# Attention products with v split into tiles of 128 tokens and dealt out 1, 2, 3, 2 over four steps

**Profiler page.** The page is one execution under the profiler, slowest core; times in us unless marked ns, Lnnn a source line. Parts: engine busy times, 40 slices in busy tenths (PEclk is TensorE's granted clock), DMA queues, the critical chain, the costliest instruction groups (busy, mean ns, idle before and its releaser), DMA issues.

```text
span 117.7 us, 2649 instructions
## 1 busy us (share of the span) xinstructions
PE 109.5 (93%) x960; PEld 82.9 (70%) x960; DVE 91.5 (78%) x194; ACT 73.4 (62%) x161; POOL 51.2 (44%) x105
## 2 busy tenths in 40 slices
PE   5988899999999999999999999999999999999920
PEld 5945555765565455555555778999999999999910
DVE  6499999788879898898755177776986899956672
ACT  0967587697989898998867645346564435546200
POOL 7852173549997765959111000222542206322211
PEclk9999999999999999999999999999999999999995
DMA  1847799000000000000000000000000000100001
GB/s 34 246 165 251 194 408 398 9 0 0 0 6 6 0 0 6 0 0 6 0 0 0 0 6 0 0 0 0 0 6 0 3 3 6 45 0 0 6 0 45
DMA packets 2877, 5.43 MB, mean 46 GB/s; under 512 B 432, under 2 KB 2224, under 8 KB 2480
## 3 DMA queue, kind: packets, MB, share of 16 engines
q1 hardware_dynamic: 2000, 4.40, 10.8%
q10 hardware_dynamic: 864, 0.85, 2.2%
HBM read 4.99 MB, written 0.26 MB: 45 GB/s over the span
## 4 chain that ended last, share of the span: by engine, by line
PE 79%; DVE 6%; issue 5%; DMA 4%; ACT 2%; POOLq 1%; POOL 1%; DVEq 0%
PE ring L1167 21%; PE o_bank L1091 15%; PE e_bank L1184 11%; PE ring L1029 9%; PE e_bank L1063 8%; DMA x_sb<-x_rows_dram 4%; PE e_bank L946 2%; PE e_bank L1072 2%; PE e_bank L951 2%; DVE junk L680 1%; PE e_bank L947 1%; PE e_bank L1075 1%; PE e_bank L1128 1%; PE e_bank L1111 1%; PE e_bank L1149 1%
## 5 line engine op out<-in xcount | busy, mean ns | idle before, releaser
L879 DVE TENSOR_REDUCE neg_max<-ring 128x2 f32<-128x1024 f32 x32 | 38.0, 1221 | 4.3 <-PE ring L1029 4.1
L516 ACT ACTIVATE probs<-e_bank 128x512 f32<-128x512 f32 x64 | 34.3, 597 | 7.6 <-PE e_bank L1063 7.1
L409 POOL TENSOR_TENSOR x<-x,scaled 128x256 f32<-128x256 f32 x14 | 10.4, 743 | 30.3 <-ACT scaled L560 17.9
L1091 PE MATMUL o_bank<-probs,v_aug 128*32 128x256 f32 x256 | 20.2, 391 | 0.0
L1063 PE MATMUL e_bank<-q_max,k_band 32*128 32x256 f32 x128 | 19.0, 326 | 0.1
L1184 PE MATMUL e_bank<-wd_sb,ctx_sb 128*128 128x128 f32 x140 | 18.3, 274 | 0.0
L1184 PEld LDWEIGHTS e_bank<-wd_sb,ctx_sb 128*128 128x128 f32 x140 | 17.0, 191 | 0.0
L821 DVE SCALAR_TENSOR_TENSOR silu<-tanh_sb,ring 128x512 f32<-128x512 f32 x18 | 12.3, 685 | 4.7 <-ACT tanh_sb L544 4.4
L1029 PE MATMUL ring<-k_band,q_band 32*128 32x512 f32 x64 | 15.5, 493 | 0.3 <-ACT k_band L451 0.2
L829 DVE TENSOR_TENSOR ctx_sb<-ring,silu 128x512 f32<-128x512 f32 x18 | 12.4, 691 | 3.6 <-PE e_bank L1184 3.2
L560 ACT ACTIVATE scaled<-e_bank,weight 128x128 f32<-128x128 f32 x24 | 7.5, 366 | 11.8 <-PE e_bank L1184 11.8
(11 more groups left out here) (166 smaller groups left out, 198.2 us busy)
## 6 DMA issues: line engine op xcount, KB each, us to landing
wg_sb<-w_gate_dram SPq DMA_DIRECT2D x1, 1152.0 KB, 5.0
wu_sb<-w_up_dram SPq DMA_DIRECT2D x1, 1152.0 KB, 8.3
wd_sb<-w_down_dram SPq DMA_DIRECT2D x1, 1152.0 KB, 10.6
ctx_sb<-ctx_t_dram ACTq DMA_DIRECT2D x2, 256.0 KB, 5.5
flip_sb<-x_flip_dram SPq DMA_DIRECT2D x2, 128.0 KB, 5.2
x_sb<-x_rows_dram ACTq DMA_DIRECT2D x1, 128.0 KB, 4.6
x_sb<-x_rows_dram SPq DMA_DIRECT2D x1, 128.0 KB, 5.2
out_dram<-x SPq DMA_DIRECT2D x1, 128.0 KB, 1.8
```

What stands on the lines that cost most here:

```text
L409: nc.gpsimd.tensor_tensor(x2_b, x2_b, scaled[:, m % 2, :], ALU.add).then_inc(added, 1)
L516: nc.scalar.activation(probs[:, w % 3, 2 * jp + half, :, :], src[:, :].rearrange("p (c t) -> p c t", c=2), ACT.Exp, scale=SCALE).then_inc( ...
L879: nc.vector.tensor_reduce(neg_max[:, g, t, 2 * jp:2 * jp + 2], ring[n % 2][:, :, :], AX.X, ALU.max, negate=True).then_inc(maxima, 1)
L1091: last = nc.tensor.matmul(o_bank[32 * j:32 * j + 32, 0:T], v_aug[:, b, 2 * cp + cc, 4 * I_OF[s] + j, :], probs[:, w % 3, j, cc, :], start= ...
```

**Timings so far.**

| | before |
|---|---|
| median of 3 runs (lowest to highest) | 119.43 us (119.34 to 119.49) |
| profiled execution: time / span | 119.45 us / 117.7 us |
| mean granted TensorE clock | 0.986 of full |
| PE (TensorE matmul) busy | 109.5 us, 93% |
| DVE (VectorE) busy | 91.5 us, 78% |
| ACT (ScalarE) busy | 73.4 us, 62% |
| share of PE in the chain that ended last | 79% |
| of it o_bank products, L1091 | 15% |
| L1091 matmuls: count, busy, mean of one | 256, 20.2 us, 391 ns |

**Task.**

```python
q = jnp.einsum('btd,hdk->bhtk', tgt, Wq) + bq[None, :, None, :]
k = jnp.einsum('bsd,hdk->bhsk', src, Wk) + bk[None, :, None, :]
v = jnp.einsum('bsd,hdk->bhsk', src, Wv) + bv[None, :, None, :]
scores = jnp.einsum('bhtk,bhsk->bhts', q, k) * scale
weights = jax.nn.softmax(scores, axis=-1)
out = jnp.einsum('bhts,bhsk->bhtk', weights, v)
```

**Change tried.** Each `p_v` becomes two calls of 128 tokens each, with the same weights, which are loaded for both. A table says how many of these run at the end of each step: one in a step with `max_rows`, then two, three and two. None runs earlier than the product it is a half of did; some run one step later. From step 32 on all that is due runs, two to a step.

```diff
+def v_products():
+    at, due, done = {}, [], 0
+    for n in range(PV_LAG + 1, PV_LAG + 1 + UNITS):
+        due += [(n - PV_LAG - 1, t) for t in range(TT)]
+        room = (1, 2, 3, 2)[(n - max_step(0)) % 4] if n < STEPS_ATT else len(due)
+        at[n] = due[done:done + room]
+        done += len(at[n])
+    return at
+
+PV_AT = v_products()
...
-            def p_v(w, cc):
-
+            def p_v(m, t):
+
+                w, cc = divmod(m, 2)
                 g, cp = divmod(w, 2)
                 b, s = divmod(g, SETS)
                 pe.wait_ge(slot_act, taken_by_act(("half", 2 * w + 1, 1)))
-                if w % 4 == 0 and cc == 0:
+                if w % 4 == 0 and cc == 0 and t == 0:
...
                 for j in range(4):
-                    last = nc.tensor.matmul(o_bank[32 * j:32 * j + 32, 0:T], v_aug[:, b, 2 * cp + cc, 4 * I_OF[s] + j, :],
-                                            probs[:, w % 3, j, cc, :], start=(w % 4 == 0 and cc == 0),
-                                            stop=(w % 4 == 3 and cc == 1), tile_position=(0, 32 * j))
-                if cc == 1:
+                    last = nc.tensor.matmul(o_bank[32 * j:32 * j + 32, P * t:P * t + P],
+                                            v_aug[:, b, 2 * cp + cc, 4 * I_OF[s] + j, :], probs[:, w % 3, j, cc, P * t:P * t + P],
+                                            start=(w % 4 == 0 and cc == 0 and t == 0),
+                                            stop=(w % 4 == 3 and cc == 1 and t == TT - 1), tile_position=(0, 32 * j))
+                if cc == 1 and t == TT - 1:
                     last.then_inc(pv_done, 1)
...
-                v = n - PV_LAG
-                if 0 <= v < UNITS and v % 2:
-                    p_v(v // 2, 0)
-                if 2 <= v <= UNITS and v % 2 == 0:
-                    p_v(v // 2 - 1, 1)
+                for part in PV_AT.get(n, ()):
+                    p_v(*part)
```

**Predicted.** The prediction took TensorE to set the pace from about 27 to 71 us, with ScalarE the close third. It summed 119.4 - 1.0 + 0.6 = 119.0 us, said 119.1 as the wait may shrink only in part, range 117.9 to 120.8.

**Effect.** The kernel needs nearly the same time, 0.3% more.

| | before | after |
|---|---|---|
| median (lowest to highest) | 119.49 us (119.34 to 122.57, 18 runs) | 119.88 us (119.59 to 120.25, 18 runs) |
| ratio, 95% interval | | 1.003 (1.0017 to 1.0042) |
| profiled execution: time / span | 119.45 / 117.7 us | 119.99 / 118.3 us |

The kernel became 0.3% slower. Now and then an execution of any of these kernels falls into a slow state, with a lower granted clock and a time 1.5% or more longer (the 122.57 us above is one); the medians of all runs hold such executions, the ratios and their intervals leave them out.

A forecast was written before the change was run, and what follows sets the result against it.

The forecast's parts named there:

- TensorE sets the pace: From about 27 to 71 us the chain of waits runs through TensorE's matmuls alone; its columns to stream stay the same.
- equal work with unequal pieces: In the chain of waits, the prediction noted a scores_t piece of 0.13 us in the quick step, two behind the maxima.
- VectorE starves once a round, for 0.30 us: Behind the step with the group's maxima; dealing feeds VectorE evenly, but the 0.30 us do not come back as such.
- the 4.76: Time in us that VectorE's four maxima need in a round of four steps, which takes 5.06 us.
- 1.0 us gained: TensorE's wait of 0.17 us a round for ScalarE to free the maxima's slot shrinks by 0.13 us, over 8 rounds.
- 0.28: Time in us that dealing takes from the step of the maxima and adds to the step two later.
- 0.6 us lost: Twice the matmuls and loads in the products with v: eight more waves a round at about 0.01 us each.
- The strongest case against: Small loads no longer hide behind streaming: 16 waves a round at 0.02 us extra add 2.5 us; slower had chance 0.33.

**Why the prediction was wrong.**

It said 119.1 us and faster; the kernel took 119.88 us, slower by 0.3% (interval 0.17 to 0.42%). The range of 117.9 to 120.8 us holds the time; the direction was missed.

**The main cause of the measured outcome.** The time taken from TensorE's products turned into waits for ScalarE. Between 27 and 57 us TensorE, VectorE and ScalarE pass work round in two and three buffers, and TensorE waits for ScalarE while its records read as busy. In the step of the maxima the products fell by 0.21 us and the step by 0.04. Two steps on, the third tile costs 0.19 us; the shorter wait in the step behind it returned 0.18. ScalarE, idle for 0.40 us behind the third tile and not for 0.22, came later to what follows, and every second round lost 0.18 us more in the scores_t piece behind the maxima (0.53 us where it was 0.35). So the rounds took 5.08 and 5.21 us in turn, where they took 5.06. With ScalarE's exponentials cut to half their elements, in a kernel that leaves out half of the softmax, these waits were gone from the dealt kernel: scores_t pieces of 0.12 to 0.19 us, rounds of 4.61. Two runs with the same number of matmuls show that the place of the tiles matters: with the dealing doubled (0, 2, 4, 2) it took 120.78 to 122.27 us in the three runs of the ratio, 1.0144 (1.0036 to 1.0252), and with the third tile one step earlier (1, 3, 2, 2) the kernel took 120.68 us, ratio 1.0096 (1.0068 to 1.0125). Of the 0.38 us that the profiled execution lost behind its fourth maximum, cutting into tiles without dealing accounts for 0.14 and dealing for 0.24. By time this split is not settled: tiles alone took 119.75 us, ratio 1.0011 (0.9985 to 1.0037).

**"TensorE sets the pace", with the same columns to stream.** This step failed. A round of 5.06 us held 4.53 us of TensorE's own work: 0.32 for the scores, 0.12 for scores_t and 0.57 for the products in each of four steps, and 0.49 for the maxima. These are the pieces of the chain in the kernel in which each exponential of ScalarE covered half of its elements. The other half microsecond were waits, above all in the scores_t pieces of 0.36 us, every second one. VectorE and ScalarE were not full either, busy for 14.71 and 14.41 of the 16.00 us from 39 to 55: no engine alone set the pace, and a round lasted as long as the passing on between them. The Trainium skill, Perfetto Trace Analysis, section Tensor Engine Instruction, says that the profiler estimates the end of a matmul from its size and a memory delay and does not observe it. The trace agrees in this, that TensorE reads as busy for all of 16.00 us from 39 to 55 us while such waits stand in it. The sign was there in advance: equal work with unequal pieces, 0.13 and 0.36 us.

**VectorE starves once a round, for 0.30 us, behind the step of the maxima.** Rightly read, and rightly not counted as a gain. But the cause was not the length of that step alone. With the same light exponentials and the old products VectorE did 17 maxima in 19.67 us without a gap, with the same 0.57 us of products in the step of the maxima. So the waits for ScalarE had made TensorE late. That is about 1.16 us for one maximum and 4.63 for four, not the 4.76 that the prediction took them to need: the rest were short waits.

**"1.0 us gained" from the wait for the slot of the maxima.** This term of the sum had the wrong sign. The prediction priced 0.13 us a round of a wait of 0.17 us for ScalarE to free that slot, and gave no reason why the slot would come free sooner against TensorE's arrival. The wait went from 0.17 to 0.20 us, the piece that holds it from 0.35 to 0.37, and the scores_t piece ahead of it from 0.12 to 0.28 us. ScalarE had been fed later, by the longer step two before, so the slot came free later too. The sum also counts 8 rounds, while the table deals in the six that begin at steps 9 to 29. And what left the step of the maxima was 0.21 us of products, not 0.28. Without the gain the prediction's sum would have been 120.0 us, near the 119.88 measured, but partly by luck: of its 0.6 us for the doubled matmuls the profiled execution shows 0.14, and the dealing, which it had as a gain, lost 0.24.

**"0.6 us lost" to eight more waves a round.** Too large, and by time not to be told from nothing. The chain has 0.57 us for sixteen records as it had for eight, and a round with tiles alone is 0.02 us longer; to the end of the profiled execution it is 0.14 us. The Trainium skill, TensorEngine Tiling (Array Packing), section Instruction Overhead, gives each matmul about 60 cycles of overhead. Added to each of eight more matmuls one after another, that would be an estimated 0.2 us a step at 2.4 GHz; no such cost shows here, where four strips work side by side. The section also says that one column takes as long as 60; as such a floor it would not touch matmuls of 128 columns, and the rows agree. The strongest case against, loads that no longer hide (120.9 us), did not happen.

**What stays open.** Why every second round lost 0.15 us and the others 0.02 is not shown. The long rounds are those behind a copy of o_bank by ScalarE (0.38 us), in which it has the least idle time to give (0.34 us of a round in the kernel before, 0.57 in the other rounds), but dealing inside them is not what costs: with just these rounds and the last left undealt they still took 5.20 us, and the kernel 119.67 us where 119.3 was expected; with no round dealt each took 5.08. A kernel with that copy on another engine was not made. Leaving only the last round undealt took 119.76 us, ratio 1.001 (0.9989 to 1.003), which decides nothing. With light exponentials VectorE sets the pace, so whether dealing would pay with both out of the way was not seen.

**What to carry to other kernels.**

In a ring of engines with two or three buffers each, first take the waits out of each engine's round: compare the same group of matmuls in different steps, and count the shortest as its work. In this kernel work moved within TensorE's round gave nothing back, as the place that it left stood among waits that grew; it cost nothing only as far as a wait followed the place that it went to, and ahead of a piece that feeds the next engine it starved that engine. Lighten the suspected partner in both kernels, and see whether the change is worth anything without it.

**What the runs showed of the hardware.**

An f32 product of 128 rows by 32 columns in four column strips side by side costs TensorE the same in waves of 128 columns as in waves of 256: eight records in 0.57 us became sixteen in 0.57 us, their loads included. A burst of eight records of the small kind takes 0.36 us, one of twenty-four 0.79: about 0.215 us for each eight and 0.14 that a burst costs whatever its length. One of thirty-two takes 1.01 us, which fits. What the 0.14 us are spent on was not tried; that matmuls of another tiling stand before and behind each burst is a guess at it. The kernel dealt 0, 2, 4, 2 has three bursts a round in place of four, and its products take 2.15 us in place of 2.29; its rounds were longer all the same.
